# Moving low-rank sums, softplus batches and router products to other PSUM places in a Mamba-like mixer with a routed expert layer

### What does this kernel compute?

```python
def mixer(x):                       # called on layernorm(x)
    xz = einsum('bld,ed->ble', x, W_in)
    xs, z = xz[..., :d_inner], xz[..., d_inner:]
    xc = silu(causal_depthwise_conv4(xs, conv_w) + conv_b)
    dt = einsum('ble,fe->blf', xc, W_x)[..., :32]
    a = softplus(einsum('blr,er->ble', dt, W_dt) + b_dt)
    y = xc * a
    return einsum('ble,de->bld', y * silu(z), W_out) + x

def experts(x):                     # called on layernorm(x)
    expert_idx = argmax(x @ W_router, axis=-1)
    h = gelu(x @ W1[expert_idx] + b1[expert_idx])
    return layernorm(h @ Wo + bo + x) * gamma + beta

x = x + layernorm(mixer(layernorm(x)))
x = x + layernorm(experts(layernorm(x)))
```

### Which lines change?

- The low-rank sums of the second half go into the other 64 rows of banks 4 and 5 and no longer wait for the copies of the first half; the copies of the first half (`dve_dt(v, 0)`) move ahead of the convolution of group 18; `pe_dt` reads its rows accordingly.
- Six batches of four softplus products, at groups 18, 20, 22, 24, 26 and 28, instead of five at 19, 22, 24, 27 and 29. The projection's first iteration has no softplus then; the products of iterations 1 to 10 stay where they were, but for 24 and 25, which now stand behind the first half tile of iteration 1. The low-rank sums of the last two groups move behind the second half tile of iteration 0.
- The logits of tiles 0 to 11 and all ranks go to columns of their own in bank 7, beside the order table; VectorE sets columns 0 to 255 to zero first, and the products add to that. Logits of tiles 12 to 15 stay in bank 6, in columns of their own. Waits of transposes, logits, ranks and table are set anew.

```diff
-BATCH = {19: 0, 22: 1, 24: 2, 27: 3, 29: 4}
+BATCH = {18: 0, 20: 1, 22: 2, 24: 3, 26: 4, 28: 5}
...
         return PS[(6, 4, 5, 7, 0, 1, 2, 3)[i]]
+    def lg_cols(i):
+
+        return PS[7][:, 4 * i:4 * i + 4] if i < 12 else PS[6][:, 4 * (i - 12):4 * (i - 12) + 4]
+
+    def rk_cols(i):
+
+        return PS[7][:, 64 + 4 * i:68 + 4 * i]
+
     def tp_bank(i):
...
     def dt_buf(u):
-        return PS[6 + u % 2 if u < 24 else 4 + u % 2], ab[u % 4] if u < 20 else av[u % 4]
+        return PS[6 + u % 2 if u < 24 else 4 + u % 2], ab[u % 4] if u < 24 else av[u % 4]
+
+    def xp_rows(gs, j):
+
+        r = 64 * (j if gs < 16 else 1 - j)
+        return slice(r, r + 64)
     def wq_of(c):
...
                 load_w1(g, n)
             g.wait_ge(S["xp_pe"], 32)
-            g.wait_ge(S["ya_ve"], 20)
+            g.wait_ge(S["ya_ve"], 24)
             for n in range(2):
...
                         t.wait_ge(S["t_ve"], it - 1)
                     pe_outproj(t, it, 0)
-                if it == 0:
-                    pe_xp(t, 30)
-                    pe_xp(t, 31)
                 if 0 <= it - 5:
...
                 if it < NT:
                     pe_outproj(t, it, 1)
+                if it == 0:
+                    pe_xp(t, 30)
+                    pe_xp(t, 31)
                 if 0 <= it - 2 < NT:
                     pe_ln2_transpose(t, it - 2)
             t.wait_ge(S["inv_ve"], 1)
-            t.matmul(PS[7][:, 40:40 + NCH], T["inv"][:], T["sel"][:], start=True, stop=True).then_inc(S["ix_pe"], 1)
+            t.matmul(PS[7][:, 256:256 + NCH], T["inv"][:], T["sel"][:], start=True, stop=True).then_inc(S["ix_pe"], 1)
             t.wait_ge(S["tab_ve"], 1)
...
         def pe_xp(t, gs):
             s16 = gs % 16
             t.wait_ge(S["xc_act"], gs + 1)
-            if gs == 16:
-                t.wait_ge(S["dt_ve"], 2)
             for j in range(2):
-                ins = t.matmul(PS[4 + j][64 * j:64 * j + 64, :], T["wx"][:, 64 * s16:64 * s16 + 64],
+                ins = t.matmul(PS[4 + j][xp_rows(gs, j), :], T["wx"][:, 64 * s16:64 * s16 + 64],
                                xc[gs % 3][:, 512 * j:512 * (j + 1)], start=(s16 == 0), stop=(s16 == 15),
...
             if u >= 2:
                 t.wait_ge(S["sp_act"], u - 1)
-            r = 64 * (blk % 2) + 32 * (c % 2)
+            r = 64 * (blk % 2 if blk < 2 else 1 - blk % 2) + 32 * (c % 2)
             t.matmul(dt_buf(u)[0][:], T["wdt"][r:r + 32, 128 * c:128 * (c + 1)],
...
         def pe_outproj(t, it, half):
             bank = 2 * (it % 2) + half
-            if it < 11:
+            if 1 <= it <= 10 and (it, half) != (1, 0):
                 for u in range(2):
...
                                T["id_bf"][:], start=False, stop=(j == 3), skip_group_check=True)
             ins.then_inc(S["op_pe"], 1) if half == 1 else None
+            if (it, half) == (1, 0):
+                for u in range(2):
+                    pe_dt(t, 24 + u)
         def pe_ln2_transpose(t, i):
...
                 t.wait_ge(S["sp_act"], 64)
             if 1 <= i < 12:
-                t.wait_ge(S["oh_ve"], i)
-            if 2 <= i < 12:
-                t.wait_ge(S["pos_ve"], i - 1)
+                t.wait_ge(S["lt_act"], i)
             if i >= 14:
...
             if i == 0:
                 t.wait_ge(S["smallr"], 48)
-            if i >= NT - 3:
-                t.wait_ge(S["pos_ve"], i)
+                t.wait_ge(S["z7_ve"], 1)
+            if i > 12:
+                t.wait_ge(S["oh_ve"], i)
             for k in range(8):
-                ins = t.matmul(PS[6][:, 0:4], T["ln2T"][:, 128 * k:128 * (k + 1)], T["wrt"][:, 4 * k:4 * k + 4],
-                               start=(k == 0), stop=(k == 7), skip_group_check=True)
+                ins = t.matmul(lg_cols(i), T["ln2T"][:, 128 * k:128 * (k + 1)], T["wrt"][:, 4 * k:4 * k + 4],
+                               start=(i >= 12 and k == 0), stop=(k == 7), skip_group_check=True)
             ins.then_inc(S["lg_pe"], 1)
...
         def pe_rank(t, i):
...
             if i >= 1:
                 t.wait_ge(S["pos_ve"], i)
-            if i + 1 < 12:
-                t.wait_ge(S["lt_act"], i + 2)
-            t.matmul(PS[6][:, 16:20], T["up_bf"][:], oh[:, i, :], start=True, stop=False, skip_group_check=True)
+            t.matmul(rk_cols(i), T["up_bf"][:], oh[:, i, :], start=False, stop=False, skip_group_check=True)
             if i == NT - 1:
                 t.wait_ge(S["t_ve"], NT - 1)
                 t.matmul(PS[0][:, 0:4], T["one_bf"][:], ohs[:, NT, :], start=True, stop=True)
-            t.matmul(PS[6][:, 16:20], T["one_bf"][:], ohs[:, i, :], start=False, stop=True,
+            t.matmul(rk_cols(i), T["one_bf"][:], ohs[:, i, :], start=False, stop=True,
                      skip_group_check=True).then_inc(S["rk_pe"], 1)
...
         def pe_inverse(t, i):
...
             t.wait_ge(S["pos_ve"], i + 1)
-            t.matmul(PS[7][:, 128:256], T["rowh"][:], T["colh"][:], start=(i == 0), stop=(i == NT - 1),
+            if i + 1 < 12:
+                t.wait_ge(S["oh_ve"], i + 2)
+            t.matmul(PS[7][:, 128:256], T["rowh"][:], T["colh"][:], start=False, stop=(i == NT - 1),
                      skip_group_check=True).then_inc(S["inv_pe"], 1)
...
         def pe_order(t, r):
...
                 if gs < 8:
                     stats_x(9 + gs)
+                if gs == 18:
+                    dve_dt(v, 0)
                 if gs - 1 in BATCH:
...
                 if 9 <= 8 + gs <= 16 and (8 + gs) % 2 == 1:
                     evac_ln(8 + gs)
-                if gs == 18:
-                    dve_dt(v, 0)
+            v.memset(PS[7][:, 0:256], 0.0).then_inc(S["z7_ve"], 1)
             dve_dt(v, 1)
...
                     b = 2 * (i % 2)
                     stats(17 + i, 128, PS[b][:], PS[b + 1][:], S["bn1_ve"], 0)
-                if 1 <= it <= 11:
+                if 2 <= it <= 11:
                     for u in (2, 3):
                         dve_ya(v, 20 + 4 * (it - 1) + u)
-                if it < 11:
+                if 1 <= it <= 10:
                     for u in (0, 1):
...
                 if 0 <= i < NT:
                     r4 = T["rt4"]
-                    if i >= 1:
-                        v.wait_ge(S["rk_pe"], i)
                     v.wait_ge(S["lg_pe"], i + 1)
-                    after(v.reduce_max(r4[:, 0:1], PS[6][:, 0:4], axis=AX.X))
-                    after(v.scalar_tensor_tensor(r4[:, 4:8], PS[6][:, 0:4], r4[:, 0:1], kt[:, K_TIE:K_TIE + 4],
+                    after(v.reduce_max(r4[:, 0:1], lg_cols(i), axis=AX.X))
+                    after(v.scalar_tensor_tensor(r4[:, 4:8], lg_cols(i), r4[:, 0:1], kt[:, K_TIE:K_TIE + 4],
                                                  ALU.is_ge, ALU.mult))
...
             v.wait_ge(S["tr_pe"], 17)
             for j in range(2):
-                v.tensor_copy(T["dt"][64 * j:64 * j + 64, 512 * hh:512 * (hh + 1)], PS[4 + j][64 * j:64 * j + 64, :]
-                              ).then_inc(S["dt_ve"], 1)
+                rows = xp_rows(16 * hh, j)
+                v.tensor_copy(T["dt"][rows, 512 * hh:512 * (hh + 1)], PS[4 + j][rows, :]).then_inc(S["dt_ve"], 1)
         def dve_ya(v, u):
...
         def dve_ranks(v, i, after):
             v.wait_ge(S["rk_pe"], i + 1)
-            if i < NT - 4:
+            if i + 1 < 12:
                 v.wait_ge(S["lg_pe"], i + 2)
...
         def dve_rank(v, i):
-            return v.scalar_tensor_tensor(T["rt4"][:, 8:12], PS[6][:, 16:20], 0.0, oh[:, i, :],
+            return v.scalar_tensor_tensor(T["rt4"][:, 8:12], rk_cols(i), 0.0, oh[:, i, :],
                                           ALU.add, ALU.mult, accum_out=T["posf"][:, i:i + 1])
...
         def dve_rows(v, i):
...
                     evac_ln(8 + gs)
                 if gs in BATCH:
-                    if gs == 19:
+                    if gs == 18:
                         s.wait_ge(S["cst2"], 48)
...
                         s.wait_ge(S["lg_pe"], i)
                     s.copy(T["ln2T"][:], tp_bank(i)).then_inc(S["lt_act"], 1)
-                if it < 11:
+                if 1 <= it <= 10:
                     act_softplus(s, 20 + 4 * it)
...
                     s.activation(ln2[i % 3][:], xt[(17 + i) % 5][:, 0:D], AF.Identity, scale=rs[:, col:col + 1],
                                  bias=nm[:, col:col + 1]).then_inc(S["ln2_act"], 1)
-                if it < 11:
+                if 1 <= it <= 10:
                     act_softplus(s, 22 + 4 * it)
             s.preload_act_table_set("gelu_and_others")
             s.wait_ge(S["tab_ve"], 1)
```

More of the change, by code:

```diff
@@ L90 @@
     "op_pe", "bn1_ve", "rs2_pl", "t_ve", "bn2_ve", "rs3_pl", "ln2_act", "tp_pe", "lt_act",
-    "lg_pe", "oh_ve", "rk_pe", "pos_ve", "inv_pe", "inv_ve", "ix_pe", "or_pe", "or_act", "ord_out", "ord_in",
+    "z7_ve", "lg_pe", "oh_ve", "rk_pe", "pos_ve", "inv_pe", "inv_ve", "ix_pe", "or_pe", "or_act", "ord_out", "ord_in",
     "bo", "yb_ve", "wa0", "wa1", "wa2", "wa3",
@@ L1102, in dve_tables @@
```

(2 more changed lines are left out.)

### What does the profiler show before the change?

One profiled execution on the slowest core, in us unless ns is written; L12 is line 12 of the kernel. 1 busy time (PEld: TensorE's weight loads), 2 busy tenths in 40 slices (PEclk: granted clock), 3 DMA queues, 4 the chain that ended last, 5 costly groups with the idle time before them and its releaser, 6 DMA issues.

```text
span 1025.2 us, 18420 instructions; the slowest of 8 cores (1004.1 to 1025.2 us)
## 1 busy us (share of the span) xinstructions
PE 922.6 (90%) x6373; PEld 542.9 (53%) x6373; DVE 646.1 (63%) x1690; ACT 495.2 (48%) x934; POOL 221.7 (22%) x385
## 2 busy tenths in 40 slices
PE   2799999899989999923899999999999999999991
PEld 1344444344434445512788888888886444444440
DVE  4598677578766888781466666666661320366974
ACT  4466454477876674220356555555554000173942
POOL 4232211111112222217011111111114111224530
PEclk9899999899999999965899999999999999999996
DMA  9767566465529645416077777777768958987651
GB/s 229 159 123 154 73 95 113 72 104 87 88 45 174 176 122 157 134 60 184 12 117 118 123 121 115 118 122 125 122 112 150 275 85 127 171 222 219 202 188 61
DMA packets 54099, 134.67 MB, mean 131 GB/s; under 512 B 7988, under 2 KB 16308, under 8 KB 54007
## 3 DMA queue, kind: packets, MB, share of 16 engines
q0 software_dynamic: 41568, 102.37, 54.2%
q1 hardware_dynamic: 12440, 31.14, 10.5%
HBM read 180.50 MB, written 20.99 MB: 197 GB/s over the span
## 4 chain that ended last, share of the span: by engine, by line
PE 80%; DVE 6%; issue 5%; ACT 5%; DMA 1%; POOL 1%; another core or an unknown queue 0%; DVEq 0%; SPq 0%; POOLq 0%; ACTq 0%
PE ps L786 24%; PE ps L623 22%; PE ps L578 11%; PE ps L687 10%; PE ps L592 5%; PE ps L771 2%; ACT junk L1280 1%; PE ps L677 1%; DMA x<-x_loc 1%; DVE acc L1002 1%; PE ps L757 1%; PE ps L662 1%; ACT Y L1296 1%; PE ps L708 1%; PE ps L614 1%
## 5 line engine op out<-in xcount | busy, mean ns | idle before, releaser
L623 PE MATMUL ps<-lnT,win 128*128 128x512 bf16 (+1 forms) x1152 | 238.0, 363 | 7.0 <-issue 3.7
L1353 ACT ACTIVATE h<-ps,b1w 128x256 f32 (+1 forms) x352 | 157.3, 447 | 157.0 <-PE ps L786 99.0
L623 PEld LDWEIGHTS ps<-lnT,win 128*128 128x128 bf16 x1152 | 102.2, 99 | 133.0 <-issue 23.3
L786 PE MATMUL ps<-xsT,wc 128*128 128x256 bf16 (+1 forms) x1440 | 136.5, 255 | 0.0
L1002 DVE SCALAR_TENSOR_TENSOR acc<-xs,conv_w,acc 128x512 f32<-128x512 bf16 x192 | 129.9, 747 | 0.0
L786 PEld LDWEIGHTS ps<-xsT,wc 128*128 128x128 bf16 x1440 | 123.2, 98 | 11.6
L1123 DVE COPY wc<-wq 128x512 bf16 x360 | 99.7, 298 | 35.3 <-PE ps L786 7.9
L687 PE MATMUL ps<-wout,y 128*128 128x512 bf16 x512 | 115.9, 379 | 0.0
L578 PE MATMUL ps<-wq,h 128*128 128x512 bf16 x512 | 110.7, 379 | 0.0
L786 PE MATMUL ps<-xsT,wd 128*128 128x256 bf16 x720 | 105.0, 272 | 2.3 <-ACT h L1353 0.5
L1280 ACT ACTIVATE junk<-Y,fsc 128x1024 bf16<-128x1024 f32 x28 | 31.9, 1139 | 143.7 <-DVE fsc L984 140.0
(11 more groups left out here) (183 smaller groups left out, 1132.6 us busy)
## 6 DMA issues: line engine op xcount, KB each, us to landing
wq<-w_t POOLq DMA_DIRECT2D x60, 512.0 KB, 6.3
x<-x_loc SPq DMA_DIRECT2D x32, 512.0 KB, 5.9
win<-w_in_t POOLq DMA_DIRECT2D x64, 256.0 KB, 4.5
x_tok<-x SPq DMA_DIRECT2D x16, 512.5 KB, 9.5
wq<-wo_t POOLq DMA_DIRECT2D x16, 512.0 KB, 6.6
h<-wo_t POOLq DMA_DIRECT2D x7, 1024.0 KB, 18.4
wout<-w_out_t POOLq DMA_DIRECT2D x8, 512.0 KB, 6.8
ln_tok<-ln SPq DMA_DIRECT2D x16, 256.0 KB, 3.8
```

The costliest lines, as they stand in the source:

```text
L623: ins = t.matmul(PS[q % 4][:, 0:n], win[slot][:, 128 * k:128 * (k + 1)], lnT[:, k, c0:c0 + n], start=(k == 0), stop=(k == 7))
L786: ins = t.matmul(ps_slot(s), wc_place(g, s)[:, 128 * k:128 * (k + 1)], xs_slot(s)[:, 4 * kh + k, :], start=(kh == 0 and k == 0 and s < 7), ...
L1353: s.activation(h[:, bass.ds(v + hrow(m), width(w))], ps, AF.Gelu, bias=T["b1w"][:, 32 * w + m:32 * w + m + 1]).then_inc(S["g_act"], 1)
```

### What were the times without the change?

| what | us |
|---|---|
| time of the kernel, median of 3 runs | 1028.71 (1025.96 to 1029.64) |
| span of the profiled execution, slowest core (core 3) | 1025.2 |
| spans of the 8 cores in it | 1004.1 to 1025.2 |
| busy: TensorE / VectorE / ScalarE / POOL | 922.6 / 646.1 / 495.2 / 221.7 |
| share of the chain that ended last: TensorE / VectorE / ScalarE | 80% / 6% / 5% |

### What happened to the run time?

New time over old: 0.988, so faster.

| what | before | after |
|---|---|---|
| time, median of 5 runs each, us | 1028.38 | 1016.64 (1014.13 to 1024.08) |
| ratio after / before | | 0.988, 95% interval 0.9855 to 0.9904 |
| span of the profiled execution, core 3, us | 1025.2 | 1014.8 |
| chain that ended last: TensorE / VectorE | 80% / 6% | 78% / 9% |

The change made the kernel 1.2% faster. All ratios leave out runs in which cores of one die took longer at a lower granted clock, here the run of 1024.08 us and, in the experiment that undoes the rows, two of four runs (1040.09 and 1117.83 us). The next table cuts the path into stages by the start times of TensorE's and VectorE's instructions in the timeline of each core; a cell is the median of the eight cores of one profiled execution, in us. The first stage begins at the first low-rank product, the last ends where VectorE writes the gather's indices (`idxw`).

A forecast was written before the change was run, and what follows sets the result against it. From the mixer to the router tables the path was taken as nearly TensorE alone; -6.4 + 0.4 - 1.0 - 3.9 - 1.2 = -12.1 us gave 1016.6 us, stated as 1017, range 1012 to 1022.5.

The forecast's parts named there:

- Step 1: At the 17th mixer group, the low-rank sums' 3.73 us wait for VectorE and the slow matmuls behind it go: -6.4 us.
- Step 2: In the mixer, a sixth softplus batch costs TensorE one more 0.42 us wait on ScalarE: +0.4 us.
- Step 3: At the output projection's start, the 2.53 us softplus wait and slow 0.87 us pair shrink but don't vanish: -1.0 us.
- Step 4: Router transposes no longer wait for the one-hot of the tile before, 3.9 us in nine places: -3.9 us.
- Step 5: In the router's tail, the last logits no longer wait for the rank before, 0.61 us twice: -1.2 us.
- The way to a slower end: VectorE and ScalarE can't keep up; six batches each make TensorE wait 2.53 us: 1036 us, chance of slower 0.03.

### Why was the prediction right, and where a step of it failed?

The forecast was 1017 us, a sum of five steps of -12.1 us; measured were 1016.64 us and, over the stages that the change touches, -11.2 us. The total agrees so closely partly by luck: the gain of the transposes was forecast too small, those of the projection's start and the tail too large, and these misses partly cancel.

**The main cause** of the gain is that two waits of TensorE on VectorE went away: the wait of the second half's first low-rank sums for VectorE's copies (3.73 us and, on most cores, a slow stretch of 2.7 us behind it; the mixer became 5.4 us shorter), and the wait of each tile's router transposes for the one-hot of the tile before (5.5 us over the projection's tile loop). Done alone, the copies' new place made the kernel before 4.9 us faster (ratio 0.9952); with the one-hot wait alone put back into the kernel after, the loop took 125.85 instead of 119.85 us and the kernel 1021.13 us, a ratio of 0.9946 to the kernel before instead of 0.988.

**Step 1, the low-rank sums, -6.4 us: the wait was read rightly, what removes it only in part.** The prediction named two means, the other 64 rows and the copies' new place ahead of the convolution. The second does it alone: with the old rows and the old wait put back into the kernel after, the sums waited for nothing. In VectorE's queue the copies had stood behind a convolution that itself had to wait for its input, which ScalarE copies out of group 18's projection; VectorE's timeline of the kernel before, core 3:

```profile
180.66 0.49 DVE L999 TENSOR_SCALAR acc<-xs,conv_w 128x512 f32<-128x512 bf16 x1 [1.17 <-ACT xs L1320]
181.07 4.06 DVE L1002 SCALAR_TENSOR_TENSOR acc<-xs,conv_w,acc 128x512 f32<-128x512 bf16 x6
185.04 0.69 DVE L852 TENSOR_TENSOR y<-xc,sz 128x1024 bf16<-128x1024 bf16 x1
185.64 1.40 DVE L1009 CAST dt<-ps 64x512 bf16<-64x512 f32 x2
```

The copies end at 187.04 us, and the sums that waited for them start at 187.19. The Trainium skill, page "PSUM — Partial Sum Buffer", section "PSUM bank collisions raise a hardware error", says that two engines may use different 32-row quadrants of one bank at the same time, which is what the other rows would allow. No run here shows such an overlap, since the copies end more than 3 us ahead of the sums.

**Step 2, the sixth batch, +0.4 us: right for the wait, but that was not the batch's whole price.** The forecast was one more wait of 0.42 us in the mixer. TensorE waited 0.42 us for each batch, 2.1 us for five and 2.5 for six. The mixer became 5.4 us shorter and not 6.0, since the batch's products came into it too; what the new order of products cost behind the mixer stands under step 3.

**Step 3, the projection's start, -1.0 us: this step failed; it took 0.4 us more.** The prediction expected the wait for softplus there to shrink but not to vanish, as one pair of products now stands right behind another and needs its exponentials and logarithms. The wait fell as forecast in kind, from 2.53 to 1.84 us. (The pair's 0.87 us behind it is no matter of the clock: it is the same in the kernel with five batches, whose clock stayed full; by the kernel's waits the second product needs a logarithm of its own.) But behind it TensorE's clock was halved for a while on all eight cores: windows of the kernel before around the copies' wait, and of the kernel after around the softplus wait, on core 3 (window, its length, busy us and instructions by engine, then granted clock, DMA share, GB/s; the first has TensorE alone):

```profile
187.20:197.50 10.30, 10.30 (x34) 0.70 0.49 85
```

```profile
300.20:306.30 6.10, 5.94 (x20) 2.27 (x21) 3.66 (x7) 2.72 (x6) 1.05 (x3) 0.72 1.02 154
```

The granted clock is 0.70 and 0.72 of full speed over these stretches, a mix of the two levels, 1.2 and 2.4 GHz, and the 16 matmuls behind the later wait took 5.31 us instead of 3.63 (4.89 to 5.31 us over the eight cores). Before, six cores lost the clock behind the 3.73 us wait in the mixer and none of these six lost it again at the projection's start (3.63 us behind a wait of 2.53 us); the other two lost it at the start and not in the mixer. The Trainium skill, page "TensorE: Matmul & The Clock Gate", section "Part 1: The HAM clock gate", says that the clock depends on how busy the engine has been recently, and that the same kernel measures different numbers of slow matmuls from run to run; the traces agree in so far as cores that run the same program lost the clock at one of two places. So the forecast took 2.7 us out of the mixer and put nothing in at the next long idle place, where 1.7 us came back. With the copies' new place alone the loss moved in the same way: on six cores instead of two the clock fell behind the wait of 2.53 us. Nor does the sixth batch help. In the kernel before, the wait came from a late VectorE: the mixer's last SiLU started 3.0 us behind the projection's first products. In the kernel after it starts 1.5 us behind them, but ScalarE is then idle for 8.26 us until a pair of softplus products comes, and the next pair stands right behind it. With the sixth batch taken out again, so that the last stands at group 26, the SiLU starts as early, half a tile's products stand between the two pairs, the wait was 1.06 us, the clock stayed full on all cores, and the path was 2.95 us shorter.

**Step 4, the router's transposes, which no longer wait for the one-hot of the tile before, -3.9 us: right in mechanism, mis-sized; it measured -5.5 us.** The forecast took the idle rows of nine waits, 0.46 us in most. An idle row counts from the modelled end of the matmuls ahead; without a wait the next ones start before that end, 0.22 us after their start instead of 0.84, so each wait cost 0.62 us.

**Step 5, the router's tail, -1.2 us: about half, -0.7 us.** The forecast was that VectorE no longer waits twice for logits, 0.61 us each. The two waits for logits are gone, but the faster loop made VectorE late: in the last tiles TensorE needs 8.11 us for a tile and VectorE 8.23. VectorE's last statistics on the projection, kernel before and kernel after:

```profile
438.52 0.70 DVE L811 BATCH_NORM_STATS2 st<-ps 128x6 f32<-128x512 f32 x1
```

```profile
427.62 0.70 DVE L824 BATCH_NORM_STATS2 st<-ps 128x6 f32<-128x512 f32 x1
```

TensorE ended the projection at 438.34 and 426.70 us, so they began 0.18 us behind it before and 0.92 after. With the one-hot wait back VectorE began 0.15 us behind TensorE's end and the tail gained 1.4 us (22.00 to 20.57).

**The way to a slower end** that the prediction named, that batches two groups apart would make TensorE wait 2.53 us each, did not come: 0.42 us each, six times.

### What carries over to other kernels?

A wait of the busiest engine on a small copy can be a matter of where the copy stands in the other engine's queue: try its place before giving it storage of its own. When a wait goes away, look at the next idle place on the same engine, since a clock loss may only move there, and at the engine that was just fast enough for the old pace. When products move ahead, see that those left do not stand pair behind pair with a slow chain between them. Size a matmul's wait by start-to-start times of the same pair with and without it, not by the idle row.

### What did the runs show of the hardware that was not expected?

The clock of TensorE fell behind waits of 3.73, 2.53 and 1.84 us on some cores and not behind the same waits on others. Behind 3.73 us it fell on six of eight cores; behind 2.53 us on two of eight in the kernel before, and on six of eight when the wait of 3.73 us had been taken away; behind 1.84 us on all eight in the kernel after and with the one-hot wait put back, and on seven of eight with the first half's rows used again; behind 1.06 us, with five batches, on none. It did not fall at the same point of the wait either. On core 3 of the kernel before the granted clock was 0.75 from 186 to 187 us, still within the wait of 3.73 us; in the kernel after it was 1.00 until 301.5 us, when TensorE had been at work again for over 1 us after the wait of 1.84 us, and 0.50 from 302 to 305 us. Why one core loses it and another doesn't was not settled.
